# Layer-1 inverse transform in two halves of the image rows, with the first half written out during the second

**Profiler page.** The page is one execution under the profiler, slowest core; times in us unless marked ns, Lnnn a source line. Parts: engine busy times, 40 slices in busy tenths (PEclk is TensorE's granted clock), DMA queues, the critical chain, the costliest instruction groups (busy, mean ns, idle before and its releaser), DMA issues. The chain is left out here.

```text
span 8834.4 us, 200078 instructions
## 1 busy us (share of the span) xinstructions
PE 7381.1 (84%) x77472; PEld 3603.2 (41%) x77472; DVE 6421.9 (73%) x9298; ACT 5487.7 (62%) x6317; POOL 621.2 (7%) x279
## 2 busy tenths in 40 slices
PE   6987987986996897898798798699987778777877
PEld 2243243244244225325324334333334555555555
DVE  7977977986996897797797797677776545555454
ACT  6944963972991892793595496277775444444444
POOL 0000000000000000000000000155553000000000
PEclk9988988998997998898898898899999889888989
DMA  7827846854954972982883684477776423344442
GB/s 221 212 88 236 218 115 203 221 137 171 228 138 152 242 179 84 270 209 71 257 215 102 220 220 115 151 255 252 247 251 225 153 107 110 121 163 163 157 141 105
DMA packets 751644, 1574.26 MB, mean 178 GB/s; under 512 B 59280, under 2 KB 322704, under 8 KB 715920
## 3 DMA queue, kind: packets, MB, share of 16 engines
q1 hardware_dynamic: 750736, 1561.70, 58.8%
HBM read 1024.60 MB, written 536.87 MB: 177 GB/s over the span
## 5 line engine op out<-in xcount | busy, mean ns | idle before, releaser
L547 ACT ACTIVATE arena<-arena,spline_knots 128x2048 f32<-128x2048 f32 x1536 | 2971.1, 1997 | 191.3 <-DVE arena L507 190.9
L564 PE MATMUL ps<-arena,spline_weights 128*32 128x512 f32 x24576 | 2744.5, 595 | 24.4 <-ACT arena L547 24.4
L507 DVE TENSOR_SCALAR arena<-arena,spline_knots 128x2048 f32<-128x2048 f32 x1536 | 2059.2, 1342 | 250.0 <-PE ps L564 181.7
L564 PEld LDWEIGHTS ps<-arena,spline_weights 128*32 128x32 f32 x24576 | 747.2, 110 | 1940.5 <-issue 1603.4
L1114 PE MATMUL ps<-images,w_taps 128*128 128x512 f32 x2048 | 965.2, 620 | 147.9 <-ACT images L1057 87.5
L920 PE MATMUL ps<-images,wc_scaled 128*128 128x512 f32 x2048 | 975.5, 618 | 38.9 <-ACT arena L936 30.2
L1086 DVE SCALAR_TENSOR_TENSOR images<-ps,small,images 64x512 f32<-64x512 f32 x1024 | 768.0, 750 | 299.6 <-PE ps L1114 277.3
L656 DVE BATCH_NORM_STATS2 stats<-images 128x6 f32<-128x512 f32 x1024 | 615.8, 679 | 192.0 <-DMA images<-scanned 189.3
L679 PE MATMUL ps<-ident,images 128*128 128x128 f32 x4096 | 538.4, 287 | 200.3 <-DMA images<-scanned 151.2
L753 ACT ACTIVATE arena<-ps 128x512 f32<-128x512 f32 x1024 | 535.7, 603 | 271.7 <-PE ps L679 271.0
L1037 ACT ACTIVATE images<-images,row_shift,row_scale 128x256 f32<-128x256 f32 x1024 | 529.6, 594 | 256.8 <-DMA images<-mid 253.9
(11 more groups left out here) (115 smaller groups left out, 6991.6 us busy)
## 6 DMA issues: line engine op xcount, KB each, us to landing
arena<-turned_x SPq DMA_DIRECT2D x2048, 256.0 KB, 4.8
arena<-in_x SPq DMA_DIRECT2D x512, 256.0 KB, 4.5
turned_x<-images SPq DMA_DIRECT2D x128, 1024.0 KB, 7.4
mid<-images SPq DMA_DIRECT2D x32, 4096.0 KB, 26.9
images<-mid SPq DMA_DIRECT2D x64, 2048.0 KB, 11.6
scanned<-images SPq DMA_DIRECT2D x64, 2048.0 KB, 15.4
images<-scanned SPq DMA_DIRECT2D x128, 1024.0 KB, 11.7
out<-arena SPq DMA_DIRECT2D x512, 256.0 KB, 3.3
```

Of the source, the lines that this page charges most:

```text
L507: eng.tensor_scalar(SQ[n % 4], U4[i % 3], ktab[:, at + d:at + d + 1], ktab[:, at + 3 + d:at + 4 + d], ALU.max, ALU.min).then_inc(clamped, 1)
L547: eng.activation(SQ[n % 4], SQ[n % 4], ACT.Square, bias=ktab[:, at + 8 + d:at + 9 + d]).then_inc(squared, 1)
L564: last = eng.matmul(PS[q * C:(q + 1) * C, i % 4 * 2 + part, :], diag[:, at:at + C], SQ[n % 4][:, q * SC:(q + 1) * SC], start=(d == 0 and p ...
```

**Starting point.**

- time, median of 3 (lowest to highest): 8820.72 us (8813.09 to 8838.93)
- the profiled execution: its own time / span: 8836.19 us / 8834.4 us
- PE busy: 7381.1 us (84%)
- DVE busy: 6421.9 us (73%)
- ACT busy: 5487.7 us (62%)
- DMA queue of the data, share of 16 engines: 58.8%
- `mid<-images` stores: 32 of 4096 KB, median 26.9 us to landing

**Reference program.**

```python
x = x + _L0_conv_ref(_gn(x), L0_conv_grid, L0_conv_W)            # splines
x = x + _L1_conv_ref(_gn(x), R_real, R_imag, W, b)               # the inverse transform closes this one
x = x + _L2_conv_ref(_gn(x), w, b)                               # scan over the rows
x = x + _L3_conv_ref(_gn(x), kernel, conv_w, conv_b)

def _L1_conv_ref(x, R_real, R_imag, W, b):
    ...
    u = jnp.fft.irfft(spec, n=nX, axis=-2, norm='ortho')         # along h, from 32 modes
    u = jnp.einsum('kn,bcxk->bcxn', D, u)                        # along w, from 32 modes
    v_out = jnp.moveaxis(u, -3, -1)
    w = x @ W.T + b
    return jax.nn.relu(v_out + w)
```

**Patch.** In layer 1, a bank of the inverse is now 128 rows by four columns j instead of 256 rows by two. The first 32 banks cover rows 0 to 127 of both images, the last 32 cover rows 128 to 255. The channel product of a bank stays 512 columns wide; the products over the h modes become four of 128 columns where there were two of 256, so each block of weights in `QB` is loaded once in each half. When the first 32 banks have been added, SyncE issues the stores of quarters 0 and 2, while the inverse goes on; the norm stage issues only quarters 1 and 3. Layer 3 keeps its banks.

```diff
--- before.py
+++ after.py
@@ -317,9 +317,9 @@
                             eng.wait_ge(free, it(t, u) + 1 + LS)
                             eng.bn_stats(stats[:, ds((t * LS + u) * 6, 6)], X[:, ds((t * LS + u) * CH, CH)])
 
-        def spill(eng, p):
-
-            for part in range(4):
+        def spill(eng, p, parts):
+
+            for part in parts:
                 e, half = part // 2, part % 2
                 eng.dma_start(mid[ds(p * 2 + e, 1), :, half * HW // 2:(half + 1) * HW // 2].squeeze(0),
                               X[:, part * HW // 2:(part + 1) * HW // 2]).then_inc(S(f"spilled_{part}"), 16)
@@ -423,7 +423,7 @@
                 @block.sync
                 def _(eng):
                     if layer == 2:
-                        spill(eng, p)
+                        spill(eng, p, (1, 3))
                     else:
                         spline_fetch(eng, p, range(3))
 
@@ -872,12 +872,20 @@
             NB = J
             GB = 4
 
+            PARTS = 2 if layer == 1 else 1
+            JB, HB = 2 * PARTS, H // PARTS
+
+            def place(n):
+
+                part, r = divmod(n, NB // PARTS)
+                return slice(part * HB, (part + 1) * HB), r % 2, r // 2 * JB
+
             def columns(n):
-                e, jj = n % 2, n // 2 * 2
-                return X[:, e * HW:(e + 1) * HW].rearrange("p (h j) -> p h j", j=J)[:, :, jj:jj + 2]
+                rows, e, j = place(n)
+                return X[:, e * HW:(e + 1) * HW].rearrange("p (h j) -> p h j", j=J)[:, rows, j:j + JB]
 
             def bank(n):
-                return PS[:, n % 8, :].rearrange("p (h j) -> p h j", j=2)
+                return PS[:, n % 8, :].rearrange("p (h j) -> p h j", j=JB)
 
             def copy_wave(k, g):
                 src = PS[:, k % 2 * 4 + g, :].rearrange("p (i w) -> p i w", w=W)
@@ -885,11 +893,14 @@
                 return QB.rearrange("p (w i) -> p i w", i=C)[:, c:c + 2, :], src
 
             with nc.Block() as block:
-                if ahead is not None:
-                    @block.sync
-                    def _(eng):
+                @block.sync
+                def _(eng):
+                    if ahead is not None:
                         eng.wait_ge(wave, (use + 1) * NWS)
                         fetch_ahead(eng, ahead)
+                    if layer == 1:
+                        eng.wait_ge(added, use * NB + NB // 2)
+                        spill(eng, p, (0, 2))
 
                 @block.tensor
                 def _(eng):
@@ -919,11 +930,12 @@
                             e = n % 2
                             eng.matmul(bank(n), wcs[:, e * P:(e + 1) * P], columns(n), start=True, stop=False)
                         for n in range(n0, n0 + GB, 2):
-                            for k in range(2):
+                            for k in range(JB):
                                 for m in (n, n + 1):
-                                    e, j = m % 2, m // 2 * 2 + k
-                                    last = eng.matmul(bank(m)[:, :, k], QB[e * 64:(e + 1) * 64, j * P:(j + 1) * P],
-                                                      gh[e * 64:(e + 1) * 64, :], start=False, stop=(k == 1))
+                                    rows, e, j = place(m)
+                                    last = eng.matmul(bank(m)[:, :, k],
+                                                      QB[e * 64:(e + 1) * 64, (j + k) * P:(j + k + 1) * P],
+                                                      gh[e * 64:(e + 1) * 64, rows], start=False, stop=(k == JB - 1))
                             last.then_inc(summed, 1)
 
                 @block.scalar
```

**Predicted.** The prediction took the load of the next pair to be bound by DMA, with DMA idle in the inverse before it. Saving 160 us and adding 15 us on PE gave -145 us: 8675 us, between 8610 and 8770.

**Effect.** The edit saved 1.7% of the run time.

| | before | after |
|---|---|---|
| time, median of 4 (lowest to highest), us | 8820.31 (8813.09 to 8838.93) | 8671.14 (8660.31 to 8684.4) |
| ratio, 95% interval | | 0.9828 [0.9807, 0.9849] |
| span of the profiled execution, us | 8834.4 | 8682.8 |
| `mid<-images` stores, median to landing, us | 26.9 | 16.8 |

The kernel is 1.7% faster. The page after has the same HBM bytes and nearly the same busy times; the span is shorter. The 16.8 us of the stores is a median of unlike ones: of two stores issued together the first landed after 11 us and the second after 21 to 23 us.

The account below looks back on a forecast made before the run.

Parts of the forecast that it names:

- Two stores are 19 us of this stage, I take 20.: Load of the next pair: removing two of four stores, 8.4 MB at 433 GB/s, saves 20 us for each pair.
- the forecast 160: Load stage: 20 us saved for each of 8 pairs, the last pair's store being waited for ahead of the scan.
- The forecast length of 62 to 65 us for the load: Load stage: remaining stores at 433 and reads at 311 GB/s, plus start and end, take 62 to 65 instead of 84.
- They fit under the second half of the inverse.: Inverse: the two early stores, 19 us, fit under its second half, about 45 us long, where DMA is idle.
- Also removed is the stall of the compute engines, since the first quarter is free at once.: Load stage: the compute engines' standstill at 740 us goes because the first quarter is free at once.
- PE's narrow products cost 1 to 3 us for each pair, 15 us in all.: Inverse on PE: twice as many mode products at half width add 1 to 3 us a pair, 15 us in all.
- 54 ns from the columns: Inverse on PE: records of 128 columns start every 54 ns instead of 108, if the weight loads keep up.
- 56 ns from the weight loads: Inverse on PE: weights four times as wide as the forward transform's need about 56 ns, so they just keep up.
- The strongest way to the other side: Inverse on PE: wide weight loads don't hide, adding 28 us a pair, 220 in all; kernel 8880 us; chance of slower 0.08.
- The sum: Whole kernel: 160 us saved in the load stage against 15 us added on PE, -145 us, giving 8675 us.

**Why the prediction was right.**

**The main cause.** The stage that loads the next pair of images is bound by DMA, and the change takes 8.4 MB of stores out of it, to the second half of the inverse, where the DMA engines stood idle. The load fell from 82.9 to 65.0 us for each pair. That it is the amount moved, and neither which quarter nor the new shape of the banks, was shown with runs: with the new banks and all four stores left in the load stage it took 82.9 us (the kernel 1.0009 of the time before, interval 0.9999 to 1.0019); with three stores left in it 73.1 or 73.4 us, whether the first or the third quarter was the one written early (ratios 0.9924 and 0.9928); with two left 65.0 us (0.9828). Each store of 4.2 MB out of the stage is worth 8 to 10 us. The landings say how: in the first pair's stage the first read that was issued behind the stores landed 0.6 to 0.7 us after the last of them, at 754.8 us with four (issued at 725.6), 744.1 or 745.3 us with three and 732.4 us with two, and the norm came 39 to 41 us after the last store's landing each time. What sets the pace of the reads in these 40 us, DMA or the engines that free their buffers, was not tested.

**"Two stores are 19 us of this stage, I take 20."** Measured 17.9 us on average over the seven loads and 20.0 us between the last norm and the scan, where the stores and then the scan's first read are waited for. In sum 145.5 us against the forecast 160. The forecast length of 62 to 65 us for the load was met (65.0).

**"They fit under the second half of the inverse."** The two stores were issued 44 us after the first addition, 46 us ahead of the norm, and in the first pair landed 11.3 and 22.3 us after their issue. The inverse took 90.24 us with them and 90.23 us with the same banks and no stores under it: they disturbed neither PE nor DVE by anything that shows.

**"Also removed is the stall of the compute engines, since the first quarter is free at once."** The stall went, but the reason given for it was wrong. Before, in the load of the second pair, ScalarE waited 17.0 us at a stretch for TensorE, and TensorE 18.4 us for a read of the new images: the reads, issued behind four stores, landed only behind the last of them. The first quarter was no gate: its store had landed at 722.2 us, 7 us before ScalarE's first write at 729.4 us. With only the first quarter written early half of the gain was there, and writing only the third early gave as much. The Trainium skill ("DMA: Bandwidth & Descriptors", Queues, rings and completion order) says that each DMA engine consumes a ring's descriptors in order; the landings agree, since SyncE issues stores and reads alike and the first read lands 0.6 to 0.7 us behind the last store.

**"PE's narrow products cost 1 to 3 us for each pair, 15 us in all."** Measured 0.7 us for each pair and 5.7 us in all: 32 records of 128 columns take 2.06 us where 16 of 256 took 2.00, so they start every 58 ns on average. The forecast had 54 ns from the columns (half of 108) and 56 ns from the weight loads (four times the 14 ns of the forward transform's loads of 32 columns). The first was right in its mechanism: the records start in pairs 7 ns apart, one on each half of the partitions, and on one half the pace went from 215 to 111 or 112 ns. The second was right by luck: in the forward transform eight records start within 47 ns and the next eight 109 to 133 ns after the first of them, so its 14 ns is a mean over eight side by side and not the time of a narrow load. Whether columns or loads hold the 111 ns is not told by any run.

The low cost rests on the order of the products, the two halves of the partitions by turns: with four in a row on the same half the 32 records took 2.82 us, 82 ns on average, and the inverse 11.4 us more for each pair. On one half they still started every 111 to 112 ns, but both halves worked at once for only part of the time. The Trainium skill ("TensorE: Matmul & The Clock Gate", Part 3, The mechanism) says that a weight load overlaps running products only when it goes to other row groups. That loads and products of the two halves run side by side agrees; the "only" does not, as far as the records tell, whose ends are modelled: in the run with four in a row a load began at 329 ns from the first record, while the only records running, begun at 214 and 325 ns and 272 ns long, were on the same half. The same page (Back-to-back issue gap) gives about 81 ns for load and product pairs of 128 columns; the likeness to 82 ns tells nothing, since that is a mean of two other paces. By its formula under LDWEIGHTS a load of 128 columns is estimated at 107 ns; on one half loads start 108 to 112 ns apart in either order, which is near it, and two halves load at the same time.

**The strongest way to the other side** was that the wide weight loads don't hide, the records stay at 108 ns, and the kernel ends at 8880 us. It did not happen. Even with four products in a row on one side, 82 ns on average, the span was 8776.8 us in the one execution of it, below the 8834.4 of before.

**The sum.** Forecast -160 + 15 = -145 us and 8675 us; measured 8671 us. The terms measured are -145.5 + 5.7 = -139.8 us, and the two profiled spans differ by 151.6. Of the other 12 us, 6.1 lie in the forward transform and the mixing, 3.1 from the scan on. The change doesn't touch these; the forward and mixing stages summed to between 670 and 682 us in the six profiled kernels, so a difference of that size is scatter there. The last 2.6 us are spread over the rest.

**What to carry to other kernels.**

When a stage is bound by DMA and the stage ahead of it leaves DMA idle, look for the part of its traffic whose data is complete early, or can be made so by changing the order of the work: here each 4.2 MB store moved bought 8 to 10 us, whichever it was. That price holds only while the queue is the limit. The changed kernel issues its first read 15.1 us after the two stores that are left, and it lands 9.4 us after that; reads land 4.4 us after issue in the median of the page. So an estimate from these rows is that moving both of the last stores too would bring about 5 us a pair, not 16 to 20; no run tried it. Price it by bytes over the rate that the traffic reaches in that stage, and read the landings to see what waits behind what. Before narrowing products on TensorE, see whether neighbours in the order work on different halves of the partitions; that decided between 0.7 and 12 us for each pair here.

**What the runs showed of the hardware.**

- Weights of 64 partitions by 128 columns and products of 128 columns follow each other every 111 to 112 ns after the first on one half of the partitions at the full granted clock (1.00), whatever the order. With the halves taking turns both work at once, and a record starts every 58 ns on average; with four products (eight records) in a row on each half the next bank begins 554 ns after the one before, and the average is 82 ns.
- With no other transfer of the kernel in flight, two stores of 4.2 MB issued at 661.6 and 662.1 us landed after 11.3 and 22.3 us: 8.39 MB in 22.8 us from the first issue, 367 GB/s. In the load stage the same 8.4 MB was worth 17.9 us.
- Reads of 256 KB issued by SyncE behind stores of 4.2 MB landed 0.6 to 0.7 us after the last store, with two, three and four stores ahead of them.
- At 4.2 MB a step the load stage fell by 9.6 us (82.9 to the mean of 73.1 and 73.4) and then by 8.3 us (73.25 to 65.0): close to a straight line, with a slightly smaller second step.
